# Two buffers for the score operands, one fetch per unit, and one copy of x

## The diff under test

`aug` becomes two buffers, one for even and one for odd units. Instead of four fetches (of two DMAs each) at four places of the body, there is one `fetch_terms(u + 1)` right behind `send_terms(u + 1)` and ahead of `put_max(u, 2)`: two DMAs of 192 KB for group 0 and two of 576 KB for groups 1 to 3. It waits for pass 2 of the unit before the present one, and pass 1 waits at groups 0 and 1 only. `x_sb` holds 8 units in place of 16: layer 2's x overwrites layer 1's. VectorE fills the rows of ones of both buffers (two more memsets at the start).

```diff
-        x_sb = sb("x_sb", [P, UNITS * SEQ])
+        x_sb = sb("x_sb", [P, BATCH * SEQ])
-        aug = sb("aug", [P, 2, HEADS // 2, SEQ], BF16)
+        aug = sb("aug", [P, 2 * 2 * (HEADS // 2) * SEQ], BF16)
-        aug_in = [sem(f"aug_in{g}") for g in range(GROUPS)]
+        aug_in = [sem("aug_in_first"), sem("aug_in_rest")]
...
+        def aug_at(v, rows, side, pair, first, n):
+
+            at = (side * (HEADS // 2) + pair) * SEQ + first
+            return aug[rows, (v % 2) * AUG_LEN + at:(v % 2) * AUG_LEN + at + n]
...
-            def fetch_terms(v, g):
+            def fetch_terms(v):
 
                 if not active(v):
                     return
                 sp.wait_ge(terms_out, due(sp, (v + 1) * (16 * len(TERM_RUNS))))
-                sp.wait_ge(p2_full, due(sp, (v - 1) * (P2_UNITS * GROUPS) + P2_UNITS * (g + 1)))
+                sp.wait_ge(p2_full, due(sp, (v - 1) * (P2_UNITS * GROUPS)))
                 src = terms_d.rearrange("s t (d par pair) n -> par (t d) s pair n", par=2, d=DH)
-                for par in range(2):
-                    sp.dma_start(aug[HALF * par:HALF * par + TERM_ROWS, :, 2 * g:2 * g + 2, :],
-                                 src[par][:, :, 2 * g:2 * g + 2, :]).then_inc(aug_in[g], 16)
+                for part, pairs in enumerate((slice(0, 2), slice(2, HEADS // 2))):
+                    for par in range(2):
+                        dst = aug_at(v, slice(HALF * par, HALF * par + TERM_ROWS), 0, 0, 0, AUG_LEN)
+                        dst = dst.rearrange("r (s p n) -> r s p n", s=2, n=SEQ)
+                        sp.dma_start(dst[:, :, pairs, :], src[par][:, :, pairs, :]).then_inc(aug_in[part], 16)
...
-                fetch_terms(u, 1)
                 put_max(u - 1, 3)
                 swap(u + 1)
-                fetch_terms(u, 2)
                 put_max(u, 0)
                 load_wo(u - 1)
-                fetch_terms(u, 3)
                 put_max(u, 1)
                 send_terms(u + 1)
+                fetch_terms(u + 1)
                 put_max(u, 2)
-                fetch_terms(u + 1, 0)
                 load_w(u + 2)
...
-                if i == 0:
+                if g < 2 and i == 0:
                     pe.wait_ge(aug_in[g], due(pe, (u + 1) * 32))
```

More of the change, by code:

```diff
@@ L28 @@
 HALF = 64
+AUG_LEN = 2 * (HEADS // 2) * SEQ
 OW = 32
@@ L196, in build @@
         out_done = sem("out_done")
-        SETUP = 13
+        SETUP = 15
         block = ctx.enter_context(nc.Block())
@@ L205, in x_at @@
         def x_at(v):
-            return x_sb[:, (v % UNITS) * SEQ:(v % UNITS + 1) * SEQ]
+            return x_sb[:, (v % BATCH) * SEQ:(v % BATCH + 1) * SEQ]
+        def aug_at(v, rows, side, pair, first, n):
+            at = (side * (HEADS // 2) + pair) * SEQ + first
+            return aug[rows, (v % 2) * AUG_LEN + at:(v % 2) * AUG_LEN + at + n]
         def rope_table(v, k, side=None):
@@ L283, in send_terms @@
                 sp.wait_ge(part2, due(sp, (v + 1) * 2))
-                for g in range(GROUPS):
-                    sp.wait_ge(aug_in[g], due(sp, v * 32))
+                for part in aug_in:
+                    sp.wait_ge(part, due(sp, v * 32))
                 for side, t0, n, part, step in TERM_RUNS:
@@ L310, in put_max @@
                         src = nmax_t[6 * par + 3 * jj:6 * par + 3 * jj + PARTS, :]
-                        sp.dma_start(aug[row:row + PARTS, 0, 2 * g + jj, :], src).then_inc(max_in[g], 16)
+                        sp.dma_start(aug_at(v, slice(row, row + PARTS), 0, 2 * g + jj, 0, SEQ), src).then_inc(max_in[g], 16)
             def body(u):
@@ L359, in pass1 @@
                     row, pair = HALF * (j % 2), 2 * g + j // 2
-                    last = pe.matmul(out[:, n_, :], aug[row:row + TERM_ROWS, 0, pair, qt * P:(qt + 1) * P],
-                                     aug[row:row + TERM_ROWS, 1, pair, 0:length], start=True, stop=True)
+                    last = pe.matmul(out[:, n_, :], aug_at(u, slice(row, row + TERM_ROWS), 0, pair, qt * P, P),
+                                     aug_at(u, slice(row, row + TERM_ROWS), 1, pair, 0, length), start=True, stop=True)
                 last.then_inc(p1_full, 1)
@@ L376, in pass2 @@
                     last = pe.matmul(p2[:, i % RING, m * width:(m + 1) * width],
-                                     aug[row:row + AUG_ROWS, 1, pair, kt * P:(kt + 1) * P],
-                                     aug[row:row + AUG_ROWS, 0, pair, kt * P:SEQ], start=True, stop=True)
+                                     aug_at(v, slice(row, row + AUG_ROWS), 1, pair, kt * P, P),
+                                     aug_at(v, slice(row, row + AUG_ROWS), 0, pair, kt * P, width), start=True, stop=True)
                 last.then_inc(p2_full, 1)
@@ L618, in _ @@
                 ones = slice(HALF * par + HALF // 2, HALF * (par + 1))
-                dve.memset(aug[ones, 1, :, :].rearrange("p a n -> p (a n)").bitcast(F32), TWO_MINUS_ONES).then_inc(setup, 1)
+                for buf in range(2):
+                    dve.memset(aug[ones, buf * AUG_LEN + AUG_LEN // 2:(buf + 1) * AUG_LEN].bitcast(F32),
+                               TWO_MINUS_ONES).then_inc(setup, 1)
             dve.wait_ge(x_in[0], 16)
```

## The program it belongs to

```python
x = x + attn_a(layernorm(x), WQ, WK, WV, WO)          # causal softmax(q k^T / sqrt(8)) v
x = x + ffn(layernorm(x), W_r, W_k, W_v, mu_r, mu_k)
x = x + attn_b(layernorm(x), W_q, W_k, W_v, W_o)      # the same with rotary q, k; scale 1/sqrt(128)
x = x + ffn(layernorm(x), W_r, W_k, W_v, mu_r, mu_k)

def ffn(x, W_r, W_k, W_v, mu_r, mu_k):
    x_prev = shift x by one token
    xr, xk = mu_r * x + (1 - mu_r) * x_prev, mu_k * x + (1 - mu_k) * x_prev
    return sigmoid(xr @ W_r.T) * (relu(xk @ W_k.T) ** 2 @ W_v.T)
```

## Where the time went without the edit

| what | value |
|---|---|
| median of 3 runs | 819.6 us (818.97 to 823.86) |
| the profiled execution: its time, its span | 820.81 us, 818.7 us |
| busy: PE, DVE, ACT, POOL | 82%, 76%, 68%, 59% of the span |
| DMA queue of the loop | 69.16 MB, 28.5% of 16 engines' span |
| fetch of operands (`aug<-terms`) | 128 issues of 192 KB, landing after 3.5 us (median) |
| sending of terms (`terms<-parts`) | 96 issues, landing after 2.9 to 3.0 us (medians) |
| store of maxima (`aug<-nmax_t`) | 256 issues of 3 KB, no landing time on the page |
| `w_qkv<-w_all` | 16 issues of 192 KB, landing after 2.2 us |

### Profiler output for the unedited kernel

How to read it: one execution, slowest core, us unless ns; L and a number is a source line. 1 busy time by engine, 2 the same in 40 slices (tenths; PEclk the granted TensorE clock), 3 DMA queues, 4 the chain that set the end, 5 groups by cost and what they waited for, 6 DMA issues and landing times.

```text
span 818.7 us, 17394 instructions
## 1 busy us (share of the span) xinstructions
PE 669.4 (82%) x5408; PEld 284.4 (35%) x5408; DVE 621.4 (76%) x2568; ACT 557.3 (68%) x1217; POOL 480.1 (59%) x842
## 2 busy tenths in 40 slices
PE   2288888979888888987889898988989898989863
PEld 0123233424333343433434343433434343334232
DVE  3276879888696987978798988969697989869321
ACT  2236776867676687776778687867677786867711
POOL 2355656857385684846576685838486776734311
PEclk9998999999999999998999999999999999989785
DMA  6423232422223232331323232231323232310200
GB/s 199 125 65 128 70 127 52 132 65 84 67 67 128 51 131 62 102 92 29 128 70 127 51 128 70 100 93 50 104 70 127 70 128 52 123 35 26 82 13 14
DMA packets 58108, 70.28 MB, mean 86 GB/s; under 512 B 5792, under 2 KB 43552, under 8 KB 57888
## 3 DMA queue, kind: packets, MB, share of 16 engines
q1 hardware_dynamic: 58016, 69.16, 28.5%
HBM read 29.03 MB, written 27.26 MB: 69 GB/s over the span
## 4 chain that ended last, share of the span: by engine, by line
PE 28%; POOL 26%; DMA 13%; ACT 10%; SPq 9%; issue 9%; DVE 4%; POOLq 0%; ACTq 0%; DVEq 0%
PE pv L392 8%; DMA aug<-terms 7%; POOL probs L815 6%; SPq L289 5%; PE shared L420 5%; POOL qk_rest L862 4%; POOL parts L864 4%; POOL qk_rest L849 4%; PE p L360 4%; ACT probs L506 4%; DMA terms<-parts 4%; POOL qk_rot L853 4%; SPq L311 3%; PE p L376 3%; PE shared L451 2%
## 5 line engine op out<-in xcount | busy, mean ns | idle before, releaser
L636 DVE CUSTOM_DVE_ANT_0 spill<-p,causal 128x128 bf16<-128x128 f32 (+3 forms) x1024 | 449.6, 484 | 108.1 <-PE p L360 101.2
L506 ACT ACTIVATE probs<-p 128x512 f32<-128x512 f32 (+2 forms) x768 | 369.6, 530 | 65.9 <-PE p L376 65.6
L815 POOL TENSOR_SCALAR_AFFINE_SELECT probs<-probs 128x512 f32<-128x512 f32 x256 | 168.4, 663 | 232.3 <-ACT probs L506 230.5
L360 PE MATMUL p<-aug 48*128 48x256 bf16 (+3 forms) x1024 | 240.2, 316 | 59.3 <-DMA aug<-terms 33.8
L376 PE MATMUL p<-aug 51*128 51x512 bf16 (+3 forms) x1024 | 232.2, 312 | 15.2 <-ACT probs L506 10.4
L392 PE MATMUL pv<-probs,v_aug 128*32 128x512 f32 (+3 forms) x2048 | 202.2, 469 | 1.0 <-ACT o_t L514 1.0
L360 PEld LDWEIGHTS p<-aug 48*128 48x128 bf16 x1024 | 70.6, 96 | 244.9 <-DVE rmax L636 143.4
L636 DVE DVE_READ_ACCUMULATOR2_ANT rmax<- 128x1 f32 x1024 | 84.0, 82 | 0.1
L376 PEld LDWEIGHTS p<-aug 51*128 51x128 bf16 x1024 | 67.9, 95 | 40.7 <-ACT probs L506 29.2
L392 PEld LDWEIGHTS pv<-probs,v_aug 128*32 128x32 f32 x2048 | 41.3, 110 | 61.1 <-issue 56.8
L439 PE MATMUL shared<-ident,o_t 128*128 128x128 f32 x256 | 42.0, 287 | 6.5 <-DVE attn L679 5.7
(11 more groups left out here) (70 smaller groups left out, 774.8 us busy)
## 6 DMA issues: line engine op xcount, KB each, us to landing
aug<-terms SPq DMA_DIRECT2D x128, 192.0 KB, 3.5
terms<-parts SPq DMA_DIRECT2D x32, 384.0 KB, 3.0
terms<-parts SPq DMA_DIRECT2D x32, 256.0 KB, 2.9
qk_sw<-qk SPq DMA_DIRECT2D x30, 256.0 KB, 3.6
terms<-parts SPq DMA_DIRECT2D x32, 128.0 KB, 3.0
aug<-nmax_t SPq DMA_DIRECT2D x256, 3.0 KB
w_qkv<-w_all SPq DMA_DIRECT2D x16, 192.0 KB, 2.2
x_sb<-in_x SPq DMA_DIRECT2D x8, 256.0 KB, 5.7
```

The source lines that it names most:

```text
L360: last = pe.matmul(out[:, n_, :], aug[row:row + TERM_ROWS, 0, pair, qt * P:(qt + 1) * P], aug[row:row + TERM_ROWS, 1, pair, 0:length], sta ...
L506: act.activation(dst, src, ACT.Exp).then_inc(exp_done, 1)
L636: last = dve.tensor_tensor_reduce(out=spill[:, g % 2, GH * P * (qt * (qt + 1) // 2) + j * length:GH * P * (qt * (qt + 1) // 2) + (j + 1) * ...
L815: pool.affine_select(out=blk, in_=blk, compare_op=ALU.is_ge, fill=0.0, base=0, pattern=[[0, GH], [1, P]], channel_multiplier=-1).then_inc( ...
```

## Forecast, written ahead of the run

It took a GpSimd-SyncE-TensorE chain repeating every 44.31 us as the bound, with little gain on the operands; late maxima stall TensorE about 2.9 us in each of 15 units, 43 us, giving 863 us, range 838 to 884.

## On the chip

Slower: a run takes 16.9% more time than it did.

The changed kernel takes 957.8 us (median of 4 runs, 956.76 to 962.02) beside 820.7 us for the kernel before: a ratio of 1.169, with a 95% interval of 1.164 to 1.174. It is 137 us slower; forecast were 43 us.

A forecast was written before the change was run, and what follows sets the result against it.

The forecast's parts named there:

- Direction and mechanism: At pass 2 of the unit before: maxima stored behind the fetch stall in-order TensorE, 43 us over 15 units; slower 0.87.
- the time of those bytes: SyncE's merged fetch: 1,536 KB at the busy queue's 297 GB/s takes 5.3 us from about 442.5, the maxima behind it.
- The price from the issues: SyncE's order: fetch issue ends about 443.5, plus 2.75 for the maxima and 2.2 landing gives 448.5; stall about 2.9 us.
- No gain: TensorE's operand wait, 33.8 us: operands fetched first still leave at about 441.3 and land about 445, as now.
- The later fetches that went: The later fetches that the change removes were not waited for, so nothing was credited for them.
- The way to the other side: If terms land well before 441 and small stores overtake the fetch: 20 us go, about 800 us; faster by over 1%: 0.06.

## Review

### Why the prediction was wrong

**Direction and mechanism were right.** It said that the four small stores of the row maxima, which pass 2 of the unit before needs at once, come to stand behind the fetch, and that TensorE, which works in order, stalls for them in each of 15 units. TensorE's wait for these stores went from 4.0 to 110.0 us. With the stores alone put back ahead of the fetch, the wait was 4.0 us again and the kernel took 840.1 us in place of 957.8. So the main cause of the slowdown is the place of these stores in SyncE's order, behind 1,536 KB. Issued by ScalarE, and so before the fetch, they were not waited for either, and the kernel took 861 to 879 us. Whether stores from another queue would get through in the middle of the fetch is not shown.

**The step that failed is the time of those bytes.** The prediction put them at 5.3 us, at the 297 GB/s that the queue moves in its busy time on average, from 442.5 to 447.8. Pass 2 wants the maxima at 445.62, so the bytes alone gave a stall of 2.2 us; the 2.9 us that it used came from the order of issues. In one unit of the changed kernel, at 457 to 470 us of its trace, the same bytes took 9.8 us from first to last, 161 GB/s, and pass 2 got the maxima 1.7 us after the last of them. TensorE was ready for the maxima 3.3 us after the first byte (3.1 in the prediction), so the stall is 9.8 + 1.7 - 3.3 us, the 8.15 us of the trace: 4.5 us more for the bytes and 1.7 us for the stores behind them, which the sum of the bytes put at nothing. Over the 15 units the stalls are 5.0 to 8.2 us, 7 on average. The average took in faster transfers of another shape: in the kernel before, the engines moved 383 GB/s while they sent the terms (the last number of this row; before it the stretch, the engines' busy times, TensorE's granted clock and the busy share of the DMA engines).

```profile
436.50:439.50 3.00, 2.63 (x29) 1.06 (x27) 2.23 (x12) 1.68 (x4) 2.63 (x9) 1.00 1.09 383
```

**Why so slow.** Each DMA of the fetch writes 48 partitions, all in the lower or all in the upper 64 of the 128, and the large ones stand one behind the other. With the same bytes in eight DMAs of 192 KB, the order mattered: halves in turn gave 251 GB/s in a stretch of the fetch and 927.0 us for the kernel, halves apart 161 GB/s and 952.9 us. It is only part of the cause: from its first issue to its last packet a whole fetch took 8.7 us with the halves in turn and 10.0 apart, beside 10.8 in the changed kernel (medians), and 1 us of each passes before the first data; in turn it is still well over 5.3. The Trainium skill, page "SBUF — State Buffer", section "Door 1: The DMA port swizzle", says that partitions 0 to 63 reach 8 of the 16 ports, and gives, for DMAs of 1 MiB, 196 GB/s for them beside 328 for all 128. The runs here agree in that one half at a time is slower, at lower figures. That ports are the cause is not shown here, only that the order of the halves matters. One fetch that writes both halves in one DMA was not tried.

**A term that was missing.** After each of the 15 stalls TensorE's granted clock was 0.50 for at least the next 2 us, and its busy time rose by 21.3 us (690.7 less 669.4) for the same work; with the stores back ahead of the fetch it was 668.9. The prediction had no price for that.

By TensorE's own time, busy and idle, the terms add up: maxima 106.0 us (110.0 less 4.0), operands 2.8 (36.6 less 33.8), TensorE's slower work 21.3, and 4.3 more at the start for filling the ones of two buffers; together 134.4 of the 136.3 us by which the traced span grew (955.0 less 818.7).

**The price from the issues was wrong too, and hid it.** The prediction also counted the stall from the order of issues alone, the wait for the terms and the issuing of the fetch ahead of the stores, and got 2.9 us. Since that came out close to the figure from the bytes, the two seemed to confirm each other. With only 384 KB moved ahead of the stores in the old kernel, and so the same wait for the terms ahead of them, the wait for the maxima grew by 6.1 us over all units (10.1 less 4.0), 0.4 us a unit, and the kernel took 827.8 us beside 825.5, 0.5% more.

**What was right.** No gain came from the operands: their wait was 33.8 us and is 36.6. The later fetches that went were indeed not waited for: TensorE waited for operands 16 times in 16 units, and two buffers with the fetches at their old places, free of the wait for pass 2, took 823.6 us beside 822.2. The way to the other side, small stores overtaking the large fetch, did not happen in one queue: they came 1.7 us after its last data.

**What would have been faster.** The chain from the last part over the sending to the operands could be shortened without a second buffer: with the terms sent in three pairs as the parts get ready, and only group 0's fetch ahead of the stores, the kernel took 796.0 us, 3.3% less than before. Why the kernel before has units of 44.3 us beside units of 47 us stays open; the split sending leaves fewer of the long ones (3 of 12 intervals over 46 us, before 7 of 12).

### What to carry to other kernels

Ahead of a small transfer that an engine waits for, count the bytes that stand before it in the same queue, and price them with the rate of that very shape, not with the queue's average. A second buffer lets a fetch go early, but a burst that goes early moves ahead of everything issued after it: put the urgent small transfers and the next weights first and the bulk last (828.4 us instead of 865.1 for one such swap). Two estimates that agree are no check if each leaves out what the other counts.

### What the runs showed of the hardware

- Four stores of 3 KB behind 1,536 KB in one queue waited for all of it: issued by 461.56, they were in place at 469.46, 1.7 us after the fetch's last data (467.77). Put ahead of the fetch, or issued before it by ScalarE, they were waited for 4.0 and 3.7 us in the whole kernel, not 110.0.
- The only two stores from a second queue that were issued behind the first DMA of a fetch came 2.9 and 6.3 us after their issue, 7.6 and 3.5 us before the fetch's end; the last store of the next unit, ahead of its fetch, came after 1.5 us.
- The order of DMAs to the two halves of the partitions changed the rate of a stretch from 161 to 251 GB/s at 96 to 104% busy engines, and a whole fetch from 10.0 to 8.7 us (medians); a DMA engine that is busy is not one that moves bytes at its best (383 GB/s while the terms were sent).
- After each of the 15 stalls of 5.0 to 8.2 us, TensorE's granted clock was 0.50 in the following stretch, and even an idle time of 1.75 us was followed by a stretch at 0.50 (with the maxima put back ahead; 1.00 from 449 to 451 us):

```profile
453.14 0.28 PE L365 MATMUL p<-aug 48*128 48x128 bf16 x2 [1.75 <-DMA aug<-terms]
```

```profile
455.00:457.00 2.00, 2.00 (x10) 0.42 (x3) 0.59 (x4) 0.77 (x2) 0.00 (x0) 0.50 1.06 169
```

- Issuing four stores of 3 KB took 2.75 us on SyncE and 2.85 us on ScalarE.
